# A fused spectral and 3x3 convolution block on eight cores: VectorE's step in another order, column fills and one copy on other engines

## The chip, the cores and the metric

The kernel runs on all 8 cores of one Trainium2 chip. Each core computes 2 of the 16 images. The metric is the device time of the slowest core in microseconds (us). All times below are of that kind, or of one profiled execution on its slowest core (core 2), where positions are microseconds from the start of the span.

## The reference

The first layer transforms x by a 2D Hartley transform, keeps 20 x 20 modes, mixes channels with w1, transforms back, blurs along all four axes and sets the middle columns to zero. The second layer is a residual block of two 3x3 convolutions:

```
y = dht_2d(out_ht) / (H * W)
y = gaussian_smoothing_4d(y)
y = y * mask                            # columns with |freq| > 0.25 are zero
out = _bn(y, bn0...)
out = _conv3x3(out, w1)
out = _bn(out, bn1...)
out = _prelu(out, prelu1_a)
out = _conv3x3(out, w2)
out = _bn(out, bn2...)
out = out + y
out = _prelu(out, prelu2_a)
```

Because the middle columns of y are zero, columns 36 to 93 of the output are all equal to column 35: they need no convolution, only a copy.

## The kernel before

Up to about 180 us a core streams its share of x and the mixing weights from HBM and computes the kept modes. From there to about 330 us it computes the residual block for image 0 and then image 1, and the last 16 us are the store of image 1.

The residual block is cut into 9 groups of columns for each image; step n = 9 * image + group runs from 0 to 17. A group has four pairs of columns. All engines run the same list of steps, each with its own order inside a step, and meet on semaphores. In step n:

- TensorE (`conv2`, `lift_rows`, `turn_z`, lines 1088 to 1151) computes the second convolution of group n as a sum of products with split weights and values (high and low parts); in the same step it lifts rows for group n + 4. In image 0 it also does the first convolution of image 1 (`conv1`, line 1076).
- ScalarE (`step`) takes the products to `m12` (L592), makes the negative part `neg1` of group n + 4 (L551), takes `zt`, writes three of the four column pieces of group n - 1 into `obuf` (`columns`, L557), and makes the high part `v_hi` of group n + 3 (`hi`, L581). For every third group it writes the first column pair a second time at slot 12 (L583), since groups overlap by one pair there.
- GpSimd makes sums and differences `pq` of `m12` (`sums_and_differences`, L374 and L375), and three of four parts of `v_f` for group n + 4 (`transform`, L364 and L366).
- VectorE makes the low part `v_lo` of group n + 2 (`lo`, L821, and every third time the repeated column, L823), the activation `act_f` of group n + 4 (`prelu1`, L810) and its pair sums (L814), then the sum `y2` (`sum2`, L841), the last activation `y3` (`final_sum`, L851) and the fourth column piece of the same group n (`columns`, L857).

So the list on VectorE is lo, prelu1 with pair sums, sum2, final_sum, columns, and three of these read what the operation just ahead of them has written: L814 reads `act_f` of L810, L851 reads `y2` of L841, L857 reads `y3` of L851. In image 1, where nothing is left to lift, `lo` runs one group further ahead.

The equal middle columns of image 0 are filled in four parts of 16 rows once its columns are written: two on ScalarE (`fill`, L567) in step 10 and two on VectorE (L926). Those of image 1 are filled by ScalarE, one part in each of steps 11 to 14 (`fill_last`, L574). SyncE stores image 0 part by part, and SyncE and ScalarE's queue store the two halves of image 1 when its last columns are written.

Of the kernel before, what the change touches and what calls it, by code (L numbers as in the profile page):

```python
# [67 lines left out]
G = 9  # L68
# [28 lines left out]
FILL = 4  # L97

SCATTERED_BY_ACT, SCATTERED_BY_DVE = ((0, 0), (0, 1), (1, 0)), ((1, 1),)

# [10 lines left out]
def conv_seq_kernel(nc, x, wmix, wconv, pcol, prow, fwd, f2tab, cblur, ytab, lift, rowfun, ident, out):  # L113
    with ExitStack() as ctx:
# [135 lines left out]
        act_zeroed = sem("act_zeroed")  # L250
        y3_ready = sem("y3_ready")
        cols_out = [sem(f"cols_out_{e}") for e in ("act", "dve")]
        mid_ready = [sem(f"mid_ready_{e}") for e in ("act", "dve")]
        stored = [sem(f"stored{s}") for s in range(B)]
        last_mid_ready = sem("last_mid_ready")

# [48 lines left out]
        @block.sync  # L305
        def _(sp):
            def load(n):

                src = x[n] if n < NX else wmix[:, (n - NX) * XL:(n - NX + 1) * XL]
                for h in range(XS):  # L310
                    part = slice(h * XL // XS, (h + 1) * XL // XS)
                    if n >= XR:

                        sp.wait_ge(x_lo_ready, XS * (n - XR) + h + 1)
                    sp.dma_start(ring[:, n % XR, part], src[:, part]).then_inc(x_in[n % XR][h], 16)

            sp.dma_start(fwd_sb[:, :], fwd).then_inc(fwd_in, 16)
            sp.dma_start(ident_sb[:, :], ident).then_inc(ident_in, 16)
            for n in range(NX):
                load(n)  # L320
            for dst, src in ((pcol_sb[:, :], pcol), (prow_sb[:, :, :], prow)):
                sp.dma_start(dst, src).then_inc(norm_in, 16)
            sp.dma_start(f2_sb[:, :], f2tab).then_inc(f2_in, 16)
            for n in range(NX, NX + WCUT):
                load(n)
            for dst, src in ((w_f[:, :, :, :], wconv), (rowfun_sb[:, :, :], rowfun)):
                sp.dma_start(dst, src).then_inc(prep_in, 16)
            for dst, src in ((cblur_sb[:, :], cblur), (ytab_sb[:, :], ytab), (lift_sb[:, :], lift)):
                sp.dma_start(dst, src).then_inc(consts_in, 16)


            for written in cols_out:
                sp.wait_ge(written, G)
            for part in range(FILL):
                sp.wait_ge(mid_ready[part // (FILL // 2)], part % (FILL // 2) + 1)
                rows = slice(part * C // FILL, (part + 1) * C // FILL)
                for t in range(2):
                    store_rows(sp, 0, t, rows)

            sp.wait_ge(last_mid_ready, FILL)  # L340
            for written in cols_out:
                sp.wait_ge(written, G * B)
            for part in range(FILL):
                store_rows(sp, B - 1, 0, slice(part * C // FILL, (part + 1) * C // FILL))
            for b, count in enumerate((2 * FILL, 2 * FILL)):
                sp.wait_ge(stored[b], 16 * count)

        @block.gpsimd
        def _(pool):
# [79 lines left out]
            def yt_rest(t):  # L429
# [3 lines left out]
                yt_second_part(pool, t).then_inc(yt_lo_by_pool, 1)  # L433
                pool.wait_ge(yt_lo_by_pool, t)

            for j in range(LA, B * G + LA):
                sums_and_differences(j - LA)
                if j < B * G:
                    transform(j)
                done = min(j + 1, B * G)  # L440
                if j in POOL_YT_AT:
                    yt_rest(POOL_YT_AT[j])

        @block.scalar
        def _(act):
# [107 lines left out]
            def columns(n):  # L553

                act.wait_ge(y3_ready, n + 1)
                for dst, src, sign in column_pieces(n, SCATTERED_BY_ACT):
                    last = act.activation(dst, src, ACT.Copy, scale=sign)  # L557
                last.then_inc(cols_out[0], 1)

            def fill():  # L560


                for written in cols_out:
                    act.wait_ge(written, G)
                for part in range(FILL // 2):
                    rows = slice(part * C // FILL, (part + 1) * C // FILL)
                    act.activation(obuf[:, 0, rows, MID0:MID1], obuf[:, 0, rows, MID0 - 1:MID0].to_broadcast(  # L567
                        [128, C // FILL, MID1 - MID0]), ACT.Copy).then_inc(mid_ready[0], 1)

            def fill_last(part):  # L570


                rows = slice(part * C // FILL, (part + 1) * C // FILL)
                act.activation(obuf[:, B - 1, rows, MID0:MID1], obuf[:, 0, rows, MID0 - 1:MID0].to_broadcast(  # L574
                    [128, C // FILL, MID1 - MID0]), ACT.Copy).then_inc(last_mid_ready, 1)

            def hi(b, j):
                act.wait_ge(v_ready, G * b + j + 1)
# [7 lines left out]
            def step(b, g, more):  # L586
                if g >= 0:
                    act.wait_ge(m12_full, G * b + g + 1)
                    if G * b + g > 0:

                        act.wait_ge(pq_ready, G * b + g)
                    act.activation(m12[:, :, :, :], bank[:, B_BANK, :].rearrange("p (e s h) -> p e s h", e=4, s=2),  # L592
                                   ACT.Copy).then_inc(m12_out, 1)
                if g + LA < more:
                    neg_lift(b, g + LA)
                if g + LA + 1 < more:
                    zt_evac(b, g + LA + 1)
                if G * b + g > 0 and g >= 0:
                    columns(G * b + g - 1)
                if G * b + g == G * (B - 1) + 1:  # L600
                    fill()
                if 2 <= G * b + g - G * (B - 1) < 2 + FILL:
                    fill_last(G * b + g - G * (B - 1) - 2)
                if 0 <= g + HI < more:
                    if g >= 0:

                        act.wait_ge(conv_full, G * b + g + 1)
                        if G * b + g == 0:
                            act.wait_ge(kept, 1)
                    hi(b, g + HI)  # L610
                if g == 0:
                    yt_split(b, TURN_Y_AT[0])
                elif g in TURN_Y_AT and more > G:
                    yt_split(b + 1, TURN_Y_AT[g])
# [34 lines left out]
        def _(dve):  # L649
# [152 lines left out]
            def prelu1(b, j):  # L802
                n = G * b + j
                dve.wait_ge(neg1_ready, n + 1)
                if n >= AR:
# [4 lines left out]
                dve.scalar_tensor_tensor(a[:, :, 1:1 + N], neg1[:, :].rearrange("p (e h) -> p e h", e=4), C1,  # L810
                                         bank[:, Z1_BANK, :].rearrange("p (e h) -> p e h", e=4),
                                         ALU.mult, ALU.add).then_inc(act_ready, 1)
                dve.wait_ge(act_ready, n + 1)
                dve.tensor_tensor(v_f[:, n % AR, :, 1, :], a[:, :, 1:1 + N:2], a[:, :, 2:2 + N:2],  # L814
                                  ALU.add).then_inc(v1_ready, 1)

            def lo(b, j):
                n = G * b + j
                dve.wait_ge(v_hi_ready, n + 1)
                at = 4 * (j % 3)  # L820
                last = dve.tensor_tensor(v_lo[:, at:at + 4], v_f[:, n % AR], v_hi[:, at:at + 4].bitcast(F32), ALU.subtract)  # L821
                if j % 3 == 0:
                    last = dve.tensor_tensor(v_lo[:, VS], v_f[:, n % AR, 0], v_hi[:, VS].bitcast(F32), ALU.subtract)  # L823
                last.then_inc(v_lo_ready, 1)

            def yt_evac(b, t):
# [26 lines left out]
            def columns(b, g):  # L853

                dve.wait_ge(y3_ready, G * b + g + 1)
                for dst, src, sign in column_pieces(G * b + g, SCATTERED_BY_DVE):
                    last = dve.tensor_scalar(dst, src, sign, None, ALU.mult)  # L857
                last.then_inc(cols_out[1], 1)

            def step(b, g, more):  # L860

                lifted = g + LA >= more
                if 0 <= g + LO + lifted < more:
                    lo(b, g + LO + lifted)
                if g in (0, G):
                    yt_evac(b + g // G, TURN_Y_AT[0])
                elif g in TURN_Y_AT and more > G:
                    yt_evac(b + 1, TURN_Y_AT[g])
                if g + LA < more:
                    prelu1(b, g + LA)  # L870
                    if g + LA + 1 == more:
                        lo(b, g + LO + 1)
                if g in YT_REST_AT and more > G:
                    yt_rest(b, YT_REST_AT[g])
                elif g == G - 1 and more > G:
                    yt_rest(b + 1, 0)
                if g >= 0:
                    sum2(b, g)
                    final_sum(b, g)
                    columns(b, g)  # L880

            yin_evac(range(1, YIN_FIRST, 2))
            yr_evac(0, range(3))
# [29 lines left out]
            for g in range(1, G):  # L913
# [3 lines left out]
                    dve.tensor_copy(v_lo[:, VS], v_lo[:, VS + 1])  # L917
                    dve.tensor_copy(v_hi[:, VS], v_hi[:, VS + 1]).then_inc(wrapped, 1)
                step(1, g, G)
                if g == 1:  # L920

                    for written in cols_out:
                        dve.wait_ge(written, G)
                    for part in range(FILL // 2, FILL):
                        rows = slice(part * C // FILL, (part + 1) * C // FILL)
                        dve.tensor_copy(obuf[:, 0, rows, MID0:MID1], obuf[:, 0, rows, MID0 - 1:MID0].to_broadcast(  # L926
                            [128, C // FILL, MID1 - MID0])).then_inc(mid_ready[1], 1)

        @block.tensor
        def _(pe):  # L930
# [185 lines left out]
            def conv2(b, g, more, part):  # L1116
# [42 lines left out]

                if g + 1 < more:  # L1160
                    pe.wait_ge(v_lo_ready, G * b + g + 2)
                else:
                    pe.wait_ge(wrapped, 1)
                products((1, 2), 1).then_inc(m12_full, 1)
# [155 lines left out]
```

## Time and profile before

| | us |
|---|---|
| median of 3 runs | 348.09 |
| lowest and highest run | 347.91, 348.64 |
| the profiled execution's own time | 348.05 |
| its span on core 2, the slowest | 346.5 |

| engine | busy us in the span | share |
|---|---|---|
| TensorE matmul | 294.0 | 85% |
| VectorE | 244.9 | 71% |
| ScalarE | 217.9 | 63% |
| GpSimd | 102.7 | 30% |

A timeline row gives the start of an instruction in the span, its duration, engine, line, operation, what it writes and reads with shapes, and in brackets the time that the engine was idle ahead of it and what ended that. On VectorE the next instruction can start before the one ahead of it has ended, so the distance of two starts is a better price of an instruction than its duration.

### The profile page before, as it was taken

To read this page: it belongs to the slowest core of one execution; us is meant where nothing else is said; L and a number is where in the kernel's file an instruction comes from. 1 tells how busy PE (TensorE), PEld (TensorE's weight loads), DVE (VectorE), ACT (ScalarE), POOL (GpSimd) and SP (SyncE) were. 2 spreads that over 40 slices of the span, in tenths; PEclk is the share of its full clock that TensorE was granted. 3 is DMA by queue.
4 is the path that set the end of the run, shared out by engine and by line. 5 is a ranking of instruction groups with operands and counts; after the bars stand their busy time and mean duration, and the time that the engine had idled before them with its cause. 6 is when DMAs were issued, how large, how long until landed. Compare 5 with 4: busy or idle time off the path is not lost.

```text
span 346.5 us, 6900 instructions; the slowest of 8 cores (344.2 to 346.5 us)
## 1 busy us (share of the span) xinstructions
PE 294.0 (85%) x2322; PEld 282.4 (81%) x2322; DVE 244.9 (71%) x356; ACT 217.9 (63%) x317; POOL 102.7 (30%) x116
## 2 busy tenths in 40 slices
PE   0899997999998999999988989999999978896400
PEld 0799897999998989899977879989999967796300
DVE  0588785788897888465556289999977799976500
ACT  2676675777667775100036587979887998956700
POOL 8000000000000000042880266447734566662300
PEclk9999998999999999999999999999999999988955
DMA  5999999999999999993000000000000009500087
GB/s 147 330 329 336 321 343 344 313 339 345 335 329 343 318 345 302 349 322 108 1 3 0 1 2 0 2 3 1 2 0 2 1 18 289 183 0 0 3 225 259
DMA packets 13402, 59.70 MB, mean 172 GB/s; under 512 B 1724, under 2 KB 2488, under 8 KB 12344
## 3 DMA queue, kind: packets, MB, share of 16 engines
q1 hardware_dynamic: 13048, 57.16, 50.0%
q10 hardware_dynamic: 320, 2.10, 1.9%
q8 instruction: 20, 0.33, 0.4%
q14 instruction: 14, 0.11, 0.2%
HBM read 50.87 MB, written 8.39 MB: 171 GB/s over the span
## 4 chain that ended last, share of the span: by engine, by line
PE 37%; DMA 24%; DVE 18%; ACT 7%; issue 6%; POOL 1%; SPq 1%; DVEq 1%; POOLq 0%; ACTq 0%
DMA ring<-in_x_dram 24%; PE bank L963 7%; PE bank L1076 7%; PE bank L1000 6%; DVE v_lo L821 5%; PE bank L1126 4%; PE bank L969 3%; PE bank L983 3%; DVE x_lo L713 2%; ACT obuf L557 2%; DVE y L851 2%; PE bank L1112 2%; DVE act_f L810 2%; ACT x_hi L463 2%; DVE y L841 2%
## 5 line engine op out<-in xcount | busy, mean ns | idle before, releaser
L713 DVE TENSOR_TENSOR x_lo<-ring,x_hi 128x1280 fp32r<-128x1280 f32 x64 | 94.5, 1487 | 16.8 <-ACT x_hi L463 15.8
L463 ACT ACTIVATE x_hi<-ring 128x1280 fp32r<-128x1280 f32 x64 | 81.4, 1274 | 37.1 <-DMA ring<-in_x_dram 36.2
L963 PE MATMUL bank<-x_hi,fwd_split 128*80 128x256 f32 x640 | 85.8, 286 | 15.5 <-ACT x_hi L463 15.1
L963 PEld LDWEIGHTS bank<-x_hi,fwd_split 128*80 128x80 f32 x640 | 78.2, 152 | 18.9 <-issue 18.7
L1126 PE MATMUL bank<-v_hi,w_hi 128*128 128x256 f32 x144 | 43.9, 305 | 9.6 <-DVE v_lo L823 4.2
L557 ACT ACTIVATE obuf<-y,coef 64x256 f32<-64x256 f32 (+2 forms) x60 | 41.8, 696 | 8.6 <-DVE y L851 8.0
L969 PE MATMUL bank<-x_lo,fwd_split 128*80 128x256 f32 x320 | 44.8, 287 | 0.0
L278 POOL TENSOR_TENSOR xx<-hbuf 64x40 f32<-64x40 f32 (+1 forms) x8 | 2.7, 340 | 141.6 <-ACT hbuf L473 138.7
L1126 PE MATMUL bank<-v_lo,w_hi 128*128 128x256 f32 x144 | 41.6, 289 | 0.0
L1126 PE MATMUL bank<-v_hi,w_lo 128*128 128x256 f32 x144 | 41.6, 289 | 0.0
L969 PEld LDWEIGHTS bank<-x_lo,fwd_split 128*80 128x80 f32 x320 | 37.9, 150 | 0.0
L1126 PEld LDWEIGHTS bank<-v_hi,w_hi 128*128 128x128 f32 x144 | 28.5, 198 | 11.1 <-issue 10.8
L364 POOL TENSOR_TENSOR v_f<-act_f 128x512 f32<-128x512 f32 x18 | 22.3, 1240 | 39.1 <-DVE act_f L810 39.1
L821 DVE TENSOR_TENSOR v_lo<-v_f,v_hi 128x1024 fp32r<-128x1024 f32 x18 | 27.6, 1531 | 4.3 <-ACT v_hi L581 4.1
L1126 PEld LDWEIGHTS bank<-v_lo,w_hi 128*128 128x128 f32 x144 | 28.6, 198 | 0.2
L1126 PEld LDWEIGHTS bank<-v_hi,w_lo 128*128 128x128 f32 x144 | 28.5, 198 | 0.0
L374 POOL TENSOR_TENSOR pq<-m 128x256 f32<-128x256 f32 x18 | 16.8, 933 | 30.5 <-ACT m L592 23.3
L702 DVE COPY tbuf<-bank 128x160 f32<-128x160 f32 x32 | 14.4, 449 | 12.3 <-PE bank L944 12.3
L1000 PE MATMUL bank<-xx,ring 128*128 128x112 f32 x200 | 22.5, 275 | 0.0
L810 DVE SCALAR_TENSOR_TENSOR act_f<-neg,coef,bank 128x512 f32<-128x512 f32 x18 | 13.3, 739 | 13.0 <-ACT neg L551 13.0
L1000 PEld LDWEIGHTS bank<-xx,ring 128*128 128x128 f32 x200 | 22.4, 192 | 0.0
L581 ACT ACTIVATE v_hi<-v_f 128x1024 fp32r<-128x1024 f32 x18 | 19.0, 1056 | 2.8 <-PE bank L1151 1.6
(128 smaller groups left out, 500.3 us busy)
## 6 DMA issues: line engine op xcount, KB each, us to landing
ring<-in_x_dram SPq DMA_DIRECT2D x64, 640.0 KB, 16.6
ring<-in_wmix_dram SPq DMA_DIRECT2D x10, 640.0 KB, 19.6
out_dram<-obuf SPq DMA_DIRECT2D x12, 512.0 KB, 5.9
out_dram<-obuf ACTq DMA_DIRECT2D x4, 512.0 KB, 11.0
w_f<-in_wconv_dram SPq DMA_DIRECT2D x1, 768.0 KB
f_sb<-in_f2tab_dram SPq DMA_DIRECT2D x1, 487.0 KB, 18.7
prow_sb<-in_prow_dram SPq DMA_DIRECT2D x1, 320.0 KB, 17.7
fwd_sb<-in_fwd_dram SPq DMA_DIRECT2D x1, 220.0 KB, 2.8
```

The source lines that it names most:

```text
L364: pool.tensor_tensor(v[:, :, 0:4:3, :], a[:, :, 0:N].rearrange("p e (h s) -> p e s h", s=2), a[:, :, 2:2 + N].rearrange("p e (h s) -> p e ...
L463: act.activation(x_hi[:, n % 2, part], ring[:, n % XR, part], ACT.Copy).then_inc(x_hi_ready, 1)
L557: last = act.activation(dst, src, ACT.Copy, scale=sign)
L581: last = act.activation(v_hi[:, at:at + 4], v_f[:, (G * b + j) % AR], ACT.Copy)
L713: dve.tensor_tensor(x_lo[:, n % 2, part], ring[:, n % XR, part], x_hi[:, n % 2, part].bitcast(F32), ALU.subtract).then_inc(x_lo_ready, 1)
L810: dve.scalar_tensor_tensor(a[:, :, 1:1 + N], neg1[:, :].rearrange("p (e h) -> p e h", e=4), C1, bank[:, Z1_BANK, :].rearrange("p (e h) -> ...
L821: last = dve.tensor_tensor(v_lo[:, at:at + 4], v_f[:, n % AR], v_hi[:, at:at + 4].bitcast(F32), ALU.subtract)
L963: pe.matmul(full, fwd_split[:, t, i * NF:i * NF + BF], x_hi[:, n % 2, i * XW:(i + 1) * XW], start=i + t == 0, stop=False)
L969: last = pe.matmul(full, fwd_split[:, 0, i * NF:i * NF + BF], x_lo[:, n % 2, i * XW:(i + 1) * XW], start=False, stop=i == BI - 1)
L1000: last = pe.matmul(flat[:, at:at + MIX_WIDE], ring[:, n % XR, m * 128:(m + 1) * 128], xx[cut][:, x_at:x_at + MIX_WIDE], start=True, stop=True)
L1076: last = pe.matmul(bank[:, z_bank(b, n), 0:12 * NP], w[:, 2 * kh + t, :], v[:, 12 * k + t:12 * k + t + 12, :], start=m == 0, stop=m == len ...
L1126: last = pe.matmul(halves[m], w[:, 2 * m + t, :], v[:, at:at + 4, m, :], start=t == 0 and k == 0 and m == ms[0], stop=t == 1 and k == 2 an ...
```

## The change

VectorE's step becomes: lo, prelu1 (without its pair sums), columns of the step before, sum2, pair sums, final_sum. The last group's columns follow after the loop. `lo` keeps one distance (n + 2) in all steps. The repeated column of `v_lo` is no longer computed on VectorE but copied by ScalarE from slot 0 (`repeat_lo`), and TensorE waits for that copy with a semaphore of its own (`v_lo_repeated`). All eight fills go to GpSimd, one in each of steps 9 to 16, between its sums and its transform; the first of them waits until both engines have written image 0's columns. The last group's four column pieces are shared two and two, and SyncE's store of image 1's first half then waits for ScalarE's pieces alone.

```diff
+SCATTERED_LAST_BY_ACT, SCATTERED_LAST_BY_DVE = ((0, 0), (0, 1)), ((1, 0), (1, 1))
 # SyncE
-            for written in cols_out:
-                sp.wait_ge(written, G)
             for part in range(FILL):
-                sp.wait_ge(mid_ready[part // (FILL // 2)], part % (FILL // 2) + 1)
+                sp.wait_ge(mid_ready, part + 1)
...
             sp.wait_ge(last_mid_ready, FILL)
-            for written in cols_out:
-                sp.wait_ge(written, G * B)
+            sp.wait_ge(cols_out[0], G * B)
 # GpSimd
+            def fill(b, part):
+                if (b, part) == (0, 0):
+                    for written in cols_out:
+                        pool.wait_ge(written, G)
+                rows = slice(part * C // FILL, (part + 1) * C // FILL)
+                pool.tensor_copy(obuf[:, b, rows, MID0:MID1], obuf[:, 0, rows, MID0 - 1:MID0].to_broadcast(
+                    [128, C // FILL, MID1 - MID0])).then_inc(last_mid_ready if b else mid_ready, 1)
             for j in range(LA, B * G + LA):
                 sums_and_differences(j - LA)
+                if 0 <= j - LA - G < 2 * FILL:
+                    fill((j - LA - G) // FILL, (j - LA - G) % FILL)
                 if j < B * G:
                     transform(j)
 # ScalarE: fill() and fill_last() are gone
+            def repeat_lo(n):
+                act.wait_ge(v_lo_ready, n + 1)
+                act.activation(v_lo[:, VS], v_lo[:, 0].bitcast(F32), ACT.Copy).then_inc(v_lo_repeated, 1)
...
                     columns(G * b + g - 1)
+                if g > 0 and (g + 2) % 3 == 0 and g + 2 < more:
+                    repeat_lo(G * b + g + 2)
                 if 0 <= g + HI < more:
 # VectorE
-                if j % 3 == 0:
-                    last = dve.tensor_tensor(v_lo[:, VS], v_f[:, n % AR, 0], v_hi[:, VS].bitcast(F32), ALU.subtract)
...
             def step(b, g, more):
-                lifted = g + LA >= more
-                if 0 <= g + LO + lifted < more:
-                    lo(b, g + LO + lifted)
+                if 0 <= g + LO < more:
+                    lo(b, g + LO)
...
                 if g + LA < more:
                     prelu1(b, g + LA)
-                    if g + LA + 1 == more:
-                        lo(b, g + LO + 1)
...
+                if g > 0:
+                    columns(b, g - 1)
                 if g >= 0:
                     sum2(b, g)
+                if g + LA < more:
+                    pair_sums(b, g + LA)
+                if g >= 0:
                     final_sum(b, g)
-                    columns(b, g)
...
                 step(1, g, G)
-                if g == 1:
-                    ...
+            columns(B - 1, G - 1)
 # TensorE
                     pe.wait_ge(v_lo_ready, G * b + g + 2)
+                    if g % 3 == 2:
+                        pe.wait_ge(v_lo_repeated, 3 * b + g // 3 + 1)
```

## Rows read from the trace of the kernel before

**Rows 1.** Windows: stretch, length, busy us (count) of PE, PEld, DVE, ACT, POOL; clock, DMA

```profile
228.00:268.00 40.00, 39.73 (x286) 37.55 (x287) 33.22 (x46) 34.18 (x58) 21.59 (x22) 1.00 0.01 2
268.00:310.00 42.00, 35.36 (x276) 34.47 (x276) 37.73 (x44) 35.48 (x55) 28.70 (x28) 0.96 0.34 101
310.00:330.00 20.00, 11.28 (x77) 10.61 (x75) 10.49 (x15) 14.48 (x21) 4.83 (x6) 0.87 0.00 1
```

**Rows 2.** Timeline of TensorE: its three early waits, and step 9's last products

```profile
205.22 1.13 PE L1112 MATMUL bank<-lift_sb,zt 126*128 126x128 f32 x8 [0.66 <-DVE act_f L810]
...
207.74 0.36 PE L1126 MATMUL bank<-v_hi,w_hi 128*128 128x256 f32 x1 [0.25 <-DVE v_lo L821]
...
228.27 0.46 PE L1076 MATMUL bank<-u_hi,w_hi 128*128 128x504 f32 x1 [0.79 <-DVE u_lo L799]
...
276.12 0.38 PE L1151 MATMUL bank<-rowfun_sb,yt 126*128 126x128 f32 x2
```

**Rows 3.** Chain of work that ended last: start, us, what

```profile
283.93 0.86 DVE v_lo L823
...
288.91 1.51 DVE obuf L926 x2
```

**Rows 4.** Timeline of VectorE: one step with GpSimd mostly quiet

```profile
254.68 0.75 DVE L810 SCALAR_TENSOR_TENSOR act_f<-neg,coef,bank 128x512 f32<-128x512 f32 x1 [1.14 <-ACT neg L551]
255.53 0.43 DVE L814 TENSOR_TENSOR v_f<-act_f 128x256 f32<-128x256 f32 x1
256.52 0.69 DVE L841 TENSOR_TENSOR y<-pq,bank 128x512 f32<-128x512 f32 x1 [0.56 <-PE bank L1151]
257.45 0.75 DVE L851 SCALAR_TENSOR_TENSOR y<-y,pcol_sb 128x512 f32<-128x512 f32 x1 [0.24 <-DVE y L841]
258.31 0.46 DVE L857 TENSOR_SCALAR obuf<-y,coef 64x256 f32<-64x256 f32 x1
258.81 1.23 DVE L821 TENSOR_TENSOR v_lo<-v_f,v_hi 128x1024 fp32r<-128x1024 f32 x1
259.95 0.42 DVE L823 TENSOR_TENSOR v_lo<-v_f,v_hi 128x256 fp32r<-128x256 f32 x1
```

**Rows 5.** Timeline of VectorE in image 1: sum2 of steps 9 and 13, lo

```profile
278.58 0.68 DVE L841 TENSOR_TENSOR y<-pq,bank 128x512 f32<-128x512 f32 x1
...
304.94 2.07 DVE L821 TENSOR_TENSOR v_lo<-v_f,v_hi 128x1024 fp32r<-128x1024 f32 x1
306.94 0.68 DVE L841 TENSOR_TENSOR y<-pq,bank 128x512 f32<-128x512 f32 x1
```

**Rows 6.** Timeline of GpSimd: two one-input operations, transform, sums

```profile
172.90 1.49 POOL L413 TENSOR_SCALAR w_g<-w_g 128x512 f32<-128x512 f32 x1 [0.16 <-POOL w_g L412]
...
176.39 1.04 POOL L416 CAST w_hi<-w_g 128x1024 fp32r<-128x1024 f32 x1
...
304.70 1.24 POOL L364 TENSOR_TENSOR v_f<-act_f 128x512 f32<-128x512 f32 x1 [0.27 <-DVE act_f L810]
305.89 1.59 POOL L366 TENSOR_TENSOR v_f<-act_f 128x256 f32<-128x256 f32 x1
...
320.51 0.74 POOL L374 TENSOR_TENSOR pq<-m 128x256 f32<-128x256 f32 x1 [2.62 <-ACT m L592]
321.21 0.80 POOL L375 TENSOR_TENSOR pq<-m 128x256 f32<-128x256 f32 x1
```

**Rows 7.** Timeline of ScalarE: repeated column, a late step, last columns, the store

```profile
299.00 0.40 ACT L583 ACTIVATE v_hi<-v_f 128x256 fp32r<-128x256 f32 x1
...
309.13 2.86 ACT L557 ACTIVATE obuf<-y,coef 64x64 f32<-64x64 f32 x6 [2.97 <-DVE y L851]
312.02 0.98 ACT L574 ACTIVATE obuf<-obuf 128x928 f32<-128x928 f32 x1
...
327.33 2.18 ACT L557 ACTIVATE obuf<-y,coef 64x256 f32<-64x256 f32 x3 [1.09 <-DVE y L851]
...
329.65 6.46 ACTq L302 DMA_DIRECT2D out_dram<-obuf  x4
```

## Prediction before the run

> **What bounds the kernel now.** I read the windows first, cut where the work changes. From 228 to 268 us (steps 2 to 7) TensorE is busy 39.73 of 40 us, so VectorE, whatever its order, can give nothing there. From 268 to 310 (steps 8 to 13) TensorE is busy only 35.36 of 42 and VectorE 37.73: TensorE's idle 6.6 us is the most that this stretch can give. From 310 to 330 no engine reaches 15 of 20 us: a chain of hand-overs sets the pace [rows 1]. What follows 329.65 is the store of image 1, some 17 us that the change leaves alone [rows 7].
>
> Then TensorE's timeline from 200 to 228: three waits, 0.66, 0.25 and 0.79 us, all for VectorE [rows 2]. They pass straight on to all that follows, as TensorE is full after them. Then the chain that ended last: between 282 and 309 it stays on VectorE almost without a break, with the repeated column (0.86 us; of its two rows one stands) and the two fills (1.51 us) in it [rows 3]. Behind 309 it changes between VectorE, ScalarE and GpSimd.
>
> VectorE's own rows show what an order costs. L814 starts 0.10 us after the end of L810, which it reads (254.68 + 0.75 = 255.43 against 255.53), L851 0.24 after L841, L857 0.11 after L851. L823, which reads nothing of L821, starts 0.09 before its end. L821 behind L857 starts 0.04 after it, though it reads nothing of it [rows 4]: both neighbours of the half-height columns seem not to overlap with them.
>
> Last, VectorE and GpSimd block each other. At 304.94 L821 takes 2.07 us and not 1.23: GpSimd's L364 had started at 304.70 and ended at 305.94, and L821 ended 1.07 after that, at 307.01. L366 was due at 305.89, and ended at 307.48, 0.47 after L821 [rows 4 to 6]. So one instruction holds something that the other lacks, for its whole length. VectorE's operations that read PSUM (L841) keep 0.68 or 0.69 us in both surroundings [rows 4, 5].
>
> **The change part by part.** The sum is made against the profiled execution's 348.05 us, 0.04 under the median.
>
> *Order of VectorE's step.* Before, the gaps of a step are +0.10, -0.09 (L814 to L841), +0.24, +0.11, +0.04 and -0.09 (lo to prelu1), +0.31 in all. After, lo to prelu1, sum2 to pair sums, pair sums to final_sum and final_sum to lo are free of the dependence at -0.09; the two neighbours of columns stay at +0.04 by the row of L857. That is -0.28, so 0.6 us a step is saved [rows 4]. The Trainium skill (VectorE: DVE Perf Modes, The DRAIN you can't avoid) speaks against this: the pipeline flush separates any two operations, and semaphores between them cost nothing, so that a new order would give nothing. The rows disagree, as L823 starts before L821 has ended.
>
> *Early waits.* In steps -4 to -1 pair sums still follow prelu1, so only L823 (0.42 alone) goes; steps 0 and 1 also save their gaps. VectorE is ahead of TensorE's three waits by 0.4 + 2 x 0.6 = 1.6 us at the third. TensorE can get back at most 0.66 + 0.25 + 0.79 = 1.70, at least the two waits that lie behind L823, 0.91 [rows 2, 4]. I take the middle: -1.3.
>
> *Image 1 up to sum2 of step 9.* From 268 TensorE no longer covers VectorE. Columns and pair sums leave the front of sum2 or lose their gaps: at least the 0.6 of one step. At most 2.1, since TensorE's products for step 9, which sum2 adds, end at 276.12 + 0.38 = 276.50, and sum2 started at 278.58. Middle: -1.3 [rows 2, 4, 5].
>
> *Steps 9 to 13.* Before, sum2 goes from 278.58 to 306.94: 28.36 us, 7.09 a step [rows 5]. VectorE loses 0.6 a step, L823 twice and both fills; its own operations then come to under 4 us a step. What remains is the blocking. GpSimd's step is 1.50 for sums (320.51 to 322.01), 1.24 + 0.47 for transform, and now a fill. The trace of before has no fill on GpSimd; the nearest row is the CAST of 1024 columns, 1.04 us, so 928 columns take 0.95; the far one is the TENSOR_SCALAR, 1.49 for 512, which gives 2.7. A fill moves data and computes nothing, so I take the CAST's 0.95 [rows 6]. GpSimd's step is then 4.16. VectorE's blocking part is each duration less the 0.16 by which 1.07 is under 1.23: 1.07 + 0.27 + 0.59 + 0.30 = 2.23. Done strictly one after the other, a step takes 6.39 and four take 25.6; GpSimd's two `yt_lo` in them, of transform's size, add 2.5: 28.0, or -0.3 against 28.36. The other end is that nothing collides: then TensorE's 6.6 us of idle time, less the 2.1 of the term above, bound it at -4.5 [rows 1]. Since VectorE's PSUM operations (0.74 + 0.68) run beside GpSimd's, I stay near the first end: -1.0.
>
> *Fills off ScalarE.* Two of 0.98 in step 10, one in each of steps 11 to 14. The chain holds only the last, 0.98 at 312.02, between columns of step 13 and hi of step 17 [rows 7]. The first fill's wait on GpSimd holds transform(13), `yt_lo` and sums(10) behind it. They have a step of slack: hi(13) is due in ScalarE's step 10. SyncE's store of image 0 follows the fills and ends long before image 1's.
>
> *Repeated column on ScalarE.* Five copies at 0.40 (L583's size) [rows 7]. ScalarE now waits for lo(n + 2), with hi(n + 3) queued behind, and TensorE's second half of the products waits for the copy, behind up to 2.9 us of columns. In image 0 it has a whole step of slack. In image 1 it replaces a wait for L823 twice; as TensorE is not last there, I cost it at nothing. Without that cover it is at most 2.86 + 0.40 - 0.86 = 2.4 us at each of two places.
>
> *Tail.* The last columns are three pieces in 2.18; two take 1.45, and VectorE's two of about 0.46 run beside them: -0.73. With the fill, -1.71. Against it: lo(16) and lo(17) come later in VectorE's list, ahead of sum2(14) and sum2(15), and four fills lie between GpSimd's sums; a collision costs 0.95. With it: final_sum(13) comes sooner. From -0.7 (one collision) to -2.7 (none, and 1 us of earlier start); I take -1.7 [rows 4, 6, 7].
>
> Sum: 1.3 + 1.3 + 1.0 + 1.7 = 5.3, so 348.05 - 5.3 = 342.8 us. The ends of the terms give 348.05 - (0.9 + 0.6 + 0.3 + 0.7) = 345.5 and 348.05 - (1.7 + 2.1 + 4.5 + 2.7) = 337.0. The far end needs every term at its best and no collision at all, so I take 339.5 to 345.5 for this case.
>
> **Rivals.**
>
> *Every fill lands on the path.* The blocking is exclusive and in order of arrival, so each of the eight fills can hold VectorE or GpSimd's next sums for its full length. For it: L821's 2.07. Against: GpSimd is busy only 28.70 of 42 us [rows 1, 5]. Savings without fills are 1.3 + 5 x 0.6 + 2 x 0.86 + 1.51 + 0.98 + 0.73 = 9.2, eight fills cost 7.6: 346.4 us. The Trainium skill (SBUF — State Buffer, Who interferes with whom) says the same of the port pair that VectorE and GpSimd share: an exclusive lock held for a whole instruction, taken by two-input VectorE operations against a GpSimd instruction that reads SBUF. The trace agrees: 305.94 + 1.07 = 307.01.
>
> *The order gives nothing.* If the gaps stay under any order, the 5 x 0.6 = 3.0 us in image 1 are not saved: 345.8. Against it: L823's start. It is the skill's rule on the flush, above.
>
> *Slower: the fill is slow on GpSimd.* Its source repeats one element 58 times and its target is cut into 16 rows, while the CAST's operands are dense. At the TENSOR_SCALAR's pace a fill takes 2.7 us, 1.75 more. A step of 9 to 13 then takes 8.14, four with `yt_lo` 35.1, +6.7; in the tail two sums behind a fill give +3.5 - 1.7 = +1.8; the first two terms keep their 2.6. That is +5.9: 354 us. It decides from the point where six fills on the path (four, and two in the tail) eat 5.3 us, a fill of about 1.85 us. Against it: transform, whose operands are strided by two, takes 1.24 for 512 columns, no more for each than the sums' 0.74 for 256 [rows 6].
>
> **How the numbers follow.** Forecast (342.8) 0.60; every fill on the path (346.4) 0.17; the order gives nothing (345.8) 0.06; slow fill (354) 0.13; some wait that I don't see eats the gain (348) 0.04. The range runs from 339.0 to 347.4: it leaves out the slow fill and a little at either side. A measurement tells 0.2%, 0.7 us, from no change. Faster by more than that: the forecast, the order's rival and most of the first, 0.80; same 0.06; slower 0.14.
>
> **What would show it.** TensorE's three early waits gone or under 0.3 us. In steps 9 to 13 sum2 to sum2 about 6.8 us a step, with VectorE's operations lengthened beside the fills; a fill near 0.95 us. L841 followed by pair sums without a gap. The last ScalarE columns two pieces, about 1.45 us. The forecast is wrong if a fill takes over 1.8 us, if TensorE waits for the repeated column and its products then come last, or if VectorE's step of image 1 stays at 7 us.

## The result and the profile after

The changed kernel takes 342.42 us (median of 5 runs, 341.70 to 343.38) against 348.20 for the kernel before in the same comparison: a ratio of 0.9831, 95% interval 0.9812 to 0.9849. The slowest core's span went from 346.5 to 341.1 us. The forecast was 342.8. Ratios leave out the few executions in which the cores of one die ran at a lower clock and took some per cent longer.

To see where the time went I cut each core's timeline at six positions: the first product of image 0's first convolution (about 186 us), the first product of image 1's (about 228), the start of sum2 in steps 9, 13 and 17, and the issue of the store on ScalarE's queue. Each number below is the median over the 8 cores of one profiled execution, from one position to the next; "all" runs from the first to the last.

| kernel | early | to sum2(9) | steps 9 to 13 | steps 13 to 17 | end | all |
|---|---|---|---|---|---|---|
| before | 41.66 | 50.31 | 28.36 | 18.58 | 4.09 | 143.00 |
| changed | 40.25 | 48.37 | 26.62 | 18.11 | 3.36 | 136.72 |
| difference | -1.41 | -1.94 | -1.74 | -0.47 | -0.73 | -6.28 |

The load ahead of the first position differs by 0.2 us and more between executions, which is not the change's. In stages that an edit doesn't reach the positions repeat to 0.1 us: "early" is 40.22 to 40.26 in the changed kernel and all seven variants of it that keep VectorE's order and the repeated column. In steps 13 to 17 they repeat less well: 0.36 us there belongs to no edit (the run with three pieces and one, below, which also shows what it goes with). "Undone" below means that one part of the change is taken back and the rest stays; a positive number is time added to the changed kernel's stage.

The windows of the changed kernel (core 6), with the columns of [rows 1]:

```profile
227.00:266.00 39.00, 39.00 (x281) 36.80 (x281) 30.11 (x42) 35.22 (x60) 19.76 (x23) 1.00 0.01 1
266.00:308.00 42.00, 36.14 (x285) 35.27 (x284) 36.66 (x41) 33.99 (x56) 36.13 (x34) 0.96 0.42 102
```

TensorE is still full in image 0, and of its three early waits [rows 2] two are gone; the third, for `v_lo`, is still 0.24 us. In the middle stretch GpSimd, 28.70 of 42 us before, is now busy for 36.13, time in which it is blocked included. Its idle time lies almost all ahead of the first fill: from 277.00 to 302.20 us it is busy for 24.38 of 25.20. The chain of work that ended last has left VectorE there [rows 3] and runs on GpSimd:

```profile
285.63 1.06 POOL v_f L365
286.69 1.67 POOL pq L373
...
289.00 1.13 POOL obuf L442
...
291.29 1.06 POOL v_f L365
```

From one L365 to the next it is 5.66 us. That is one of the shorter steps: measured from its sum2 to the next, a step takes 8.20, 5.62, 5.66 and 7.15 us in steps 9 to 12 (medians over the cores), 6.66 on average, where it was 7.09 before [rows 5]. VectorE's timeline in the same step (against [rows 4]):

```profile
287.69 0.73 DVE L808 SCALAR_TENSOR_TENSOR act_f<-neg,coef,bank 128x512 f32<-128x512 f32 x1
288.46 0.85 DVE L857 TENSOR_SCALAR obuf<-y,coef 64x256 f32<-64x256 f32 x1
289.34 0.69 DVE L841 TENSOR_TENSOR y<-pq,bank 128x512 f32<-128x512 f32 x1
289.95 0.46 DVE L816 TENSOR_TENSOR v_f<-act_f 128x256 f32<-128x256 f32 x1
290.34 1.54 DVE L851 SCALAR_TENSOR_TENSOR y<-y,pcol_sb 128x512 f32<-128x512 f32 x1
291.80 1.63 DVE L823 TENSOR_TENSOR v_lo<-v_f,v_hi 128x1024 fp32r<-128x1024 f32 x1
```

L816 starts 0.08 before L841 ends, L823 0.08 before L851 ends. Columns (L857) overlap with neither neighbour: +0.04 ahead, +0.03 behind. The Trainium skill (VectorE: DVE Perf Modes, Two Vector instructions with no wait between them) has a rule for such a place: an operation whose input or output starts in another group of 32 partitions than the last one read or written in that memory is held until all operations before it have ended. The trace agrees: the columns lie in the upper 64 partitions, the operations on either side start at partition 0, and the two gaps are +0.04 and +0.03 where the others are -0.08. L851 and L823 take 1.54 and 1.63 instead of 0.75 and 1.23, each beside an instruction of GpSimd's transform. ScalarE's end (against [rows 7]):

```profile
322.76 1.45 ACT L568 ACTIVATE obuf<-y,coef 64x256 f32<-64x256 f32 x2 [1.02 <-DVE y L851]
```

### The profile page after: what moved, and what is told of

It reads as the page before. It is cut to its first block, busy times and chain, and to the rows that moved or that the text cites. A ratio compares the mean times of both kernels' runs of the same rounds, so it can differ in the third digit from the quotient of the medians.

```text
span 341.1 us, 6904 instructions; the slowest of 8 cores (338.4 to 341.1 us)
## 1 busy us (share of the span) xinstructions
PE 291.4 (85%) x2322; PEld 279.3 (82%) x2322; DVE 241.7 (71%) x349; ACT 213.1 (62%) x315; POOL 110.7 (32%) x124
## 4 chain that ended last, share of the span: by engine, by line
PE 37%; DMA 30%; POOL 7%; DVE 7%; ACT 6%; issue 6%; SPq 2%; DVEq 0%; ACTq 0%; POOLq 0%
DMA ring<-in_x_dram 30%; PE bank L1120 7%; PE bank L994 7%; PE bank L1070 7%; PE bank L1038 3%; PE bank L1106 3%; PE bank L977 3%; DVE x_lo L711 3%; ACT x_hi L474 2%; PE bank L957 2%; ACT obuf L568 2%; POOL v_f L365 2%; PE bank L1145 2%; SPq L317 2%; PE bank L1082 1%
## 5 line engine op out<-in xcount | busy, mean ns | idle before, releaser
L1120 PE MATMUL bank<-v_hi,w_hi 128*128 128x256 f32 x144 | 42.9, 298 | 9.1 <-DVE v_lo L823 5.5
L1120 PE MATMUL bank<-v_hi,w_lo 128*128 128x256 f32 x144 | 40.7, 282 | 0.0
L1120 PE MATMUL bank<-v_lo,w_hi 128*128 128x256 f32 x144 | 40.6, 282 | 0.0
L1120 PEld LDWEIGHTS bank<-v_hi,w_hi 128*128 128x128 f32 x144 | 27.5, 191 | 10.5 <-issue 10.3
L823 DVE TENSOR_TENSOR v_lo<-v_f,v_hi 128x1024 fp32r<-128x1024 f32 x18 | 26.8, 1491 | 1.4 <-ACT v_hi L581 1.0
L1120 PEld LDWEIGHTS bank<-v_lo,w_hi 128*128 128x128 f32 x144 | 27.6, 192 | 0.2
L373 POOL TENSOR_TENSOR pq<-m 128x256 f32<-128x256 f32 x18 | 17.6, 979 | 30.6 <-ACT m L592 30.1
L1120 PEld LDWEIGHTS bank<-v_hi,w_lo 128*128 128x128 f32 x144 | 27.4, 190 | 0.0
```

What stands on the lines that cost most here:

```text
L373: pool.tensor_tensor(pq[:, :, 0], m12[:, :, 0], m12[:, :, 1], ALU.add)
L1120: last = pe.matmul(halves[m], w[:, 2 * m + t, :], v[:, at:at + 4, m, :], start=t == 0 and k == 0 and m == ms[0], stop=t == 1 and k == 2 an ...
```

## The experiments

Seven runs undo, double or shift one part of the changed kernel, two put one part alone into the kernel before, two try a better place for the fills. Ratios are against the kernel before.

**VectorE's old order in the changed kernel.**

```diff
                     prelu1(b, g + LA)
+                    pair_sums(b, g + LA)
...
-                if g > 0:
-                    columns(b, g - 1)
                 if g >= 0:
                     sum2(b, g)
-                if g + LA < more:
-                    pair_sums(b, g + LA)
-                if g >= 0:
                     final_sum(b, g)
+                    columns(b, g)
```

> The changed kernel with VectorE's old order alone: pair sums right behind prelu1, and sum2, final_sum and columns of the same step behind each other; fills, repeated column and last scatter stay as changed. Theory (the order saves 0.6 us in each step that TensorE doesn't cover, five in image 1, and some of the early waits come back): 342.4 + 3.0 + 0.6 = 346 us, range 345 to 347, with L841 to L851 again 0.24 us apart. Rival 1 (the order gives nothing, the gaps stay under any order): 342.4 us, within 0.7. Rival 2 (the blocking between VectorE and GpSimd sets the step, so that VectorE's gaps are hidden in GpSimd's turns): 343 us, under 0.5 us a step.

Ratio 0.9881 (0.9856 to 0.9906), "all" 138.25, +1.53: early +0.60, to sum2(9) +1.98, steps 9 to 13 -1.22, later +0.22. The gap from L841 to L851 is back (VectorE's timeline):

```profile
292.46 1.20 DVE L851 SCALAR_TENSOR_TENSOR y<-y,pcol_sb 128x512 f32<-128x512 f32 x1 [0.24 <-DVE y L841]
```

So the order is worth 1.5 us here, not 3.6: the theory's size is a miss, and the first rival (no gain at all) is out. It gains 2.6 us ahead of sum2 of step 9 and gives 1.2 back in steps 9 to 13. Nearly all of that lies in step 9, which takes 8.20 us in the changed kernel and 7.04 with the old order. GpSimd's first fill has to wait for ScalarE's last columns of image 0 (GpSimd's timeline of the changed kernel):

```profile
276.35 1.02 POOL L442 COPY obuf<-obuf 128x928 f32<-128x928 f32 x1 [1.29 <-ACT obuf L568]
```

It starts 49.19 us behind the first product of image 1's first convolution under either order, 0.83 us after sum2 of step 9 in the changed kernel and 1.16 us before it with the old order. So 1.2 us of what VectorE has gained by then is waited away. Steps 10 to 12 together take 18.43 us with the new order and 18.37 with the old: there the gaps give nothing, as the second rival says.

**The fills back in their old place** (ScalarE six, VectorE two).

```diff
 # GpSimd
-                if 0 <= j - LA - G < 2 * FILL:
-                    fill((j - LA - G) // FILL, (j - LA - G) % FILL)
 # ScalarE
+                if G * b + g == G * (B - 1) + 1:
+                    fill()
+                if 2 <= G * b + g - G * (B - 1) < 2 + FILL:
+                    fill_last(G * b + g - G * (B - 1) - 2)
 # VectorE, step 10
+                    for part in range(FILL // 2, FILL):
+                        ...
```

> The changed kernel with the eight fills where they were: two on ScalarE and two on VectorE in step 10 for image 0, four on ScalarE in steps 11 to 14 for image 1. Theory (a fill on GpSimd costs the path a part of its 0.95 us, and VectorE's two and ScalarE's last one lay on the path with 1.51 and 0.98): steps 9 to 13 lose 1.51 and win back 1 to 2 us of blocking, the tail loses 0.98 and wins back about 1: 342 to 344 us. Rival (every fill on GpSimd lies on the path in full, 8 x 0.95 = 7.6): 342.4 - 7.6 + 2.5 = 337.3 us.

Ratio 0.9817 (0.9792 to 0.9841), not told from the changed kernel by the time alone; "all" 136.02, -0.70, of it -0.63 in steps 9 to 13. So moving the fills to GpSimd gained nothing; by the positions it cost 0.7, and in steps 13 to 17 it made no difference (18.05 against 18.11). The rival's 337.3 is out too: step 9 takes 5.91 us instead of 8.20, but step 10, in which ScalarE and VectorE now make four fills, takes 8.82 instead of 5.62.

**A second copy beside each fill.**

```diff
+                pool.tensor_copy(spare, obuf[:, 0, rows, MID0 - 1:MID0].to_broadcast(
+                    [128, C // FILL, MID1 - MID0])).then_inc(spare_done, 1)
                 pool.tensor_copy(obuf[:, b, rows, MID0:MID1], ...
```

`spare` is the tile `u`, which is dead by then.

> The changed kernel with a second copy of the size of a fill on GpSimd ahead of each of the eight (it writes a tile that is dead by then). Theory (VectorE and GpSimd block each other, and steps 9 to 13 are their turns one after the other): four copies of 0.95 us lie on the path in full in steps 9 to 13, +3.8, and those of the tail in part, +0 to 2: 346.2 to 348.2 us. Rival (GpSimd still has idle time, 5.9 of 42 us, and hides them): +0 to 1, 342.4 to 343.4 us.

Ratio 1.0016 (0.9995 to 1.0037): the whole gain is gone. "All" 142.84, +6.12: steps 9 to 13 +3.47, steps 13 to 17 +2.68. GpSimd's timeline of the run:

```profile
287.27 0.96 POOL L447 COPY u<-obuf 128x928 f32<-128x928 f32 x1
288.18 0.96 POOL L449 COPY obuf<-obuf 128x928 f32<-128x928 f32 x1
```

A copy takes 0.96 us when nothing blocks it; four cost 3.47, or 0.87 each, in steps 9 to 13, and four cost 2.68, or 0.67 each, behind them, more than the 0 to 2 expected there. The rival counted on 5.9 us of idle time, but GpSimd has almost none between its first fill and sum2 of step 13 (24.38 of 25.20 us busy, above), so there was nothing to hide the copies in. It is full up to 308.00 us (5.80 of 5.80). Behind that it has idle time, and step 14 still takes 1.3 us more; what passes the copies on there was not traced.

**The repeated column back on VectorE.**

```diff
+                if j % 3 == 0:
+                    last = dve.tensor_tensor(v_lo[:, VS], v_f[:, n % AR, 0], v_hi[:, VS].bitcast(F32), ALU.subtract)
                 last.then_inc(v_lo_ready, 1)
 # repeat_lo on ScalarE and TensorE's wait for v_lo_repeated are gone
```

> The changed kernel with the repeated column's low part computed on VectorE again, as part of lo, and no wait of TensorE for a copy. Theory (VectorE's list is what image 1 waits for, TensorE is not last there): two repeated columns of 0.4 to 0.9 us come back into it, and one in the early steps: 342.4 + 1.5 = 343.9 us, range 343 to 345. Rival (the copy on ScalarE is the new bound: TensorE waited up to 2.3 us for it in the changed kernel): undoing it takes that wait away, 340.5 to 342 us.

Ratio 0.9840 (0.9814 to 0.9867); "all" 137.70, +0.98: early +0.75, to sum2(9) +0.44, steps 9 to 13 -0.23. Of TensorE's early waits [rows 2] the first is back in full and the last in part (core 0 of the run):

```profile
204.98 1.13 PE L1100 MATMUL bank<-lift_sb,zt 126*128 126x128 f32 x8 [0.66 <-DVE act_f L800]
...
227.36 0.46 PE L1064 MATMUL bank<-u_hi,w_hi 128*128 128x504 f32 x1 [0.15 <-DVE u_lo L789]
```

So the move to ScalarE pays early, through one L823 of about 0.8 us, and 0.44 us on the way to sum2 of step 9; in steps 9 to 17 it pays nothing (-0.2 in all), and its new wait there costs nothing that shows. The expectation of 1.5 us was too high by half, and the time alone doesn't tell this run from the changed kernel.

**The last columns three and one again.**

```diff
-SCATTERED_LAST_BY_ACT, SCATTERED_LAST_BY_DVE = ((0, 0), (0, 1)), ((1, 0), (1, 1))
+SCATTERED_LAST_BY_ACT, SCATTERED_LAST_BY_DVE = SCATTERED_BY_ACT, SCATTERED_BY_DVE
```

> The changed kernel with the last group's columns shared three and one again. Theory (ScalarE's last pieces are the last work ahead of the store): one piece more, +0.73: 343.1 us, with the store issued 0.7 us later behind the last final_sum. Rival (the store waits for something else, such as VectorE's pieces): 342.4 us.

Ratio 0.9870 (0.9839 to 0.9901). The end takes 4.10 instead of 3.36, +0.74, as expected. Steps 13 to 17, which the edit doesn't reach, took 0.36 more in this execution. That goes with TensorE's granted clock: on four cores it was 0.61 to 0.65 on average in step 15, since it fell to the lower level of 1.2 GHz there, behind a wait of TensorE of 1.9 to 3.0 us, and the step took 3.82 to 4.41 us; on the other four it was 1.00 and the step took 3.10 to 3.12. By its time the run is 1.4 us slower than the changed kernel, more than the edit's 0.74; the times behind that ratio spread from 342.94 to 345.53.

**The two wrapped copies one step later.** TensorE's longest wait in the tail was 3.0 us for `lo` of group 17, behind these copies (0.83 and 0.81 us, blocked).

```diff
-                if g == G - 3:
-                    dve.wait_ge(kept, 1)
-                    ...
                 step(1, g, G)
+                if g == G - 3:
+                    dve.wait_ge(kept, 1)
+                    ...
```

> The changed kernel with the two copies for the wrapped column (VectorE, ahead of lo of group 17) moved behind final_sum of step 15; TensorE needs them one step later. Theory (in the tail TensorE waits for lo of group 17, which stood behind these two copies, 1.5 us as both were blocked by GpSimd; the chain goes on through m12 of step 16): 342.4 - 1.5 = 340.9 us, range 340.4 to 341.8. Rival (ScalarE's columns set the tail, lo is not last there): 342.4 us. Other rival (the copies then block in front of TensorE's last products): 342.4 to 343.4 us.

Ratio 0.9807 (0.9782 to 0.9831); "all" 136.51, steps 13 to 17 17.94, -0.17. By the positions a miss: the wait is not the bound; the time alone doesn't tell the run from the changed kernel. The chain of this run, from hi and m12 of ScalarE, passes GpSimd's sums in its place, the first of them lengthened from 0.73 to 1.69 us while VectorE's `lo` ran (310.02 to 311.24):

```profile
310.14 1.69 POOL pq L373
```

**`lo` one group ahead again in the changed kernel.**

```diff
-                if 0 <= g + LO < more:
-                    lo(b, g + LO)
+                lifted = g + LA >= more
+                if 0 <= g + LO + lifted < more:
+                    lo(b, g + LO + lifted)
...
                     prelu1(b, g + LA)
+                    if g + LA + 1 == more:
+                        lo(b, g + LO + 1)
```

> The changed kernel with lo one group further ahead again in the steps of image 1 that lift nothing (lo of group 16 behind prelu1 of step 13, lo of group 17 at the head of step 14). Theory (VectorE then waits for hi of group 17 at the head of step 14, which ScalarE writes behind the columns of step 13; sum2 of steps 13 and 14 come later, TensorE's wait for lo goes): the two nearly cancel, 341.9 us, range 341.4 to 343. Rival (TensorE's wait of up to 3 us for lo is the bound of the tail): 340 us.

Ratio 0.9926 (0.9899 to 0.9954): 346.23 us against 349.35. The expectation, 341.9 with an end of 343, is a clear miss, and so is the rival's 340; no other undone part costs as much. "All" 139.86, +3.14: steps 9 to 13 +1.97, steps 13 to 17 +1.20. VectorE's timeline of the run, then ScalarE's:

```profile
308.36 1.22 DVE L851 SCALAR_TENSOR_TENSOR y<-y,pcol_sb 128x512 f32<-128x512 f32 x1
313.69 1.23 DVE L823 TENSOR_TENSOR v_lo<-v_f,v_hi 128x1024 fp32r<-128x1024 f32 x1 [4.11 <-ACT v_hi L581]
```

```profile
309.68 2.83 ACT L568 ACTIVATE obuf<-y,coef 64x64 f32<-64x64 f32 x6 [4.35 <-DVE y L851]
312.54 1.06 ACT L581 ACTIVATE v_hi<-v_f 128x1024 fp32r<-128x1024 f32 x1
```

VectorE ends final_sum of step 13 at 309.58; ScalarE can only then write that step's six column pieces, then `hi` of group 17, and VectorE, with `lo` of group 17 at the head of its step 14, stands still for 4.11 us with sum2 of step 14 queued behind. A round of the two engines in which nothing overlaps. The other 2 us arise one step earlier, where `lo` of group 16 stands ahead of sum2 of step 13, as in the kernel before [rows 5]: step 12 takes 9.09 us instead of 7.15.

**`lo` at one distance, alone in the kernel before.** The trace of before has the same wait, in VectorE's timeline:

```profile
314.04 1.23 DVE L821 TENSOR_TENSOR v_lo<-v_f,v_hi 128x1024 fp32r<-128x1024 f32 x1 [4.05 <-ACT v_hi L581]
```

```diff
-                lifted = g + LA >= more
-                if 0 <= g + LO + lifted < more:
-                    lo(b, g + LO + lifted)
+                if 0 <= g + LO < more:
+                    lo(b, g + LO)
...
-                    if g + LA + 1 == more:
-                        lo(b, g + LO + 1)
```

> The kernel before with one edit: lo keeps its distance of two groups in image 1's last steps, instead of running one group further ahead. Theory formed from the run with lo ahead (at the head of step 14 VectorE waits 4.1 us for hi of group 17, which stands on ScalarE behind the columns of step 13, which wait for VectorE's final_sum of step 13; with lo one step later the wait has other work in front of it): 348.3 - 3 = 345.3 us, range 344.3 to 346.5, and no wait of VectorE over 1 us for hi. Rival (the gain needs the new order or the fills' move as well): 347.5 to 349 us.

345.51 us against 348.76, ratio 0.9899 (0.9877 to 0.9921); "all" 139.63, -3.37: steps 9 to 13 -1.99, steps 13 to 17 -1.40. VectorE no longer waits for `hi` in image 1, and sum2 of step 13 stands ahead of `lo` of group 16: step 12 takes 6.64 us instead of 8.64, step 13 4.74 instead of 8.21. TensorE's clock is not the cause: step 13 takes 4.73 to 4.75 us on all cores, on four at a granted clock of 1.00 and on four at 0.64 to 0.72. As expected: this one edit of four lines makes more than half of the whole gain by itself.

**The new order alone in the kernel before.** The edit is the change's in `step` but for `lo`, and columns behind the loop.

> The kernel before with VectorE's new order alone (columns of the step before ahead of sum2, pair sums behind it); lo, fills, repeated column and last scatter as before. Theory formed from the run with the order undone (the order gives 0.6 us in the early steps and 2.0 between the first convolution of image 1 and sum2 of step 9, and nothing in steps 9 to 13, where VectorE and GpSimd take turns): 348.2 - 2.6 = 345.6 us, up to 1.2 more if steps 9 to 13 lose again. Rival 1 (0.6 us in every step, steps 9 to 13 too): 342.6 to 343.2 us. Rival 2 (the order gives nothing): 348.2 us.

347.11 us against 349.35 in this comparison, ratio 0.9931 (0.9911 to 0.9951); "all" 140.12, -2.88: early -0.95, to sum2(9) -1.53, steps 9 to 13 -1.28, steps 13 to 17 +0.89. The size is the theory's (-2.6), not the first rival's (-5 and more), and the second rival is out; its place is not quite the theory's, as steps 9 to 13 gain here. No fill stands on GpSimd in this kernel, so its step 9 has no first fill to wait for ScalarE: it takes 6.36 us, 0.96 less than before. VectorE's waits in the run:

```profile
DVE v_lo L825 <- ACT v_hi L581: 7.1, 2, 4.9
```

The order brings VectorE sooner to the place where it then waits 4.9 us for `hi`, against 4.05 before.

**All fills on ScalarE, ahead of columns**, where ScalarE waited for y3; and **the fills of image 0 there, those of image 1 on GpSimd**.

```diff
+FILLS_AT = {11: ((0, 0),), 12: ((0, 1),), 13: ((0, 2),), 14: ((0, 3), (1, 0), (1, 1)), 15: ((1, 2),), 16: ((1, 3),)}
...
+                for image, part in FILLS_AT.get(G * b + g, ()):
+                    fill(image, part)
                 if G * b + g > 0 and g >= 0:
                     columns(G * b + g - 1)
```

In the second of the two, steps 11 to 14 take one part of image 0 each, and GpSimd keeps its fills of steps 13 to 16.

> The changed kernel with all eight fills on ScalarE, each ahead of columns, where ScalarE waited 0.8 to 2.6 us for y3: one in each of steps 11 to 13, three in step 14, one in each of steps 15 and 16. Theory (a fill on GpSimd costs the path most of its 0.96 us, as eight more cost 6.1; on ScalarE the waits for y3 hide it): -2 to -4 us against the changed kernel: 338.4 to 340.4 us. Rival (ScalarE becomes the bound: its columns then come late, and TensorE waits longer for the repeated column): 341.5 to 343 us, as with the fills in their old place.

> The changed kernel with the four fills of image 0 on ScalarE ahead of columns in steps 11 to 14, and those of image 1 on GpSimd in steps 13 to 16 as in the changed kernel. Theory (the four fills on GpSimd in steps 9 to 12 are those that lie on the path; those of the tail mostly don't): 339 to 340.5 us, within 0.7 of the run with all eight on ScalarE. Rival (the tail's fills block as well, as the tail grew by 2.7 us with eight more): 1.5 to 2.5 us slower than the run with all eight on ScalarE.

All on ScalarE: 340.71 us, ratio 0.9763 (0.9743 to 0.9782), "all" 134.93. Split: 339.56 us, ratio 0.9738 (0.9709 to 0.9768), "all" 133.35. By its ratio the first is 2.4 us under the changed kernel, inside the -2 to -4 expected, and its rival is out. Both take 22.76 us for steps 9 to 13, 3.86 less than the changed kernel and the mirror image of the 3.47 that four more copies cost. They differ in steps 13 to 17: 20.21 with all on ScalarE, where six fills stand in steps 13 to 16, 18.64 split, 18.11 in the changed kernel. So the split run is 1.6 us shorter than the one with all on ScalarE, where within 0.7 was expected and the rival had it slower. Timelines of ScalarE and of VectorE in the split run:

```profile
293.49 0.99 ACT L577 ACTIVATE obuf<-obuf 128x928 f32<-128x928 f32 x1
294.36 2.31 ACT L569 ACTIVATE obuf<-y,coef 64x256 f32<-64x256 f32 x3
```

```profile
289.58 0.69 DVE L852 TENSOR_TENSOR y<-pq,bank 128x512 f32<-128x512 f32 x1 [0.61 <-PE bank L1156]
```

The fill now lies in ScalarE's wait, and sum2 in one of its steps waits for TensorE's products again: VectorE and GpSimd are no longer alone at the bound. The split version has the lowest median of all, 9.2 us under the 348.76 us of the kernel before in the same comparison. Its interval lies clear of the changed kernel's, but not of that of the run with all fills on ScalarE.

## Why the prediction was right, and where not

| term | predicted | measured |
|---|---|---|
| early waits of TensorE | -1.3 | -1.41 |
| up to sum2 of step 9 | -1.3 | -1.94 |
| steps 9 to 13 | -1.0 | -1.74 |
| tail | -1.7 | -0.47 - 0.73 = -1.20 |
| sum | -5.3 | -6.28 |

All four lie within their stated ends, and the time is 0.4 us from the forecast. But for steps 9 to 13 and the tail, half of the sum, that is luck. The changed kernel with `lo` one group ahead again has all of the change but `lo`'s distance: it takes 28.59 us in steps 9 to 13 and 19.31 in steps 13 to 17, where the kernel before takes 28.36 and 18.58. So what the forecast counted on there came out at +0.2 instead of -1.0, and with the end's -0.73 at 0.0 instead of -1.7; a part of the change that it had counted as a cost made up for both.

*Order of VectorE's step.* The gaps went as the rows of before said, the two beside columns too: in the rows of the changed kernel they sum to about -0.24 against +0.31, 0.55 a step saved where 0.59 was forecast. (VectorE's own operations come to 4.0 us a step without blocking, not under 4; the sum doesn't use that.) The rival that the order gives nothing is out: undoing it costs 1.5 us. The flush rule behind that rival was read too strictly. The same section of the Trainium skill (VectorE: DVE Perf Modes, The DRAIN you can't avoid) says that a next operation that is not held starts earlier. The trace agrees: L816 starts 0.08 before L841 ends. What the 0.55 is worth is another matter: 0.60 early and 1.98 up to sum2(9), near the far end of 2.1, of which GpSimd's wait in step 9 takes back 1.16; nothing in steps 10 to 12. The rivals' 5 x 0.6 for image 1 was wrong in that.

*Early waits.* Shown: 0.75 from the repeated column and 0.60 from the order, 1.35 of 1.41. The waits that went are the first and the last, 0.66 and 0.79 us, and not the two behind L823 that the forecast took as certain: the one for `v_lo` stays. L823 was worth more than the 0.42 at which it was taken: in the first of its steps it took 0.83 us, beside GpSimd's transform.

*Steps 9 to 13: the size came from elsewhere.* That VectorE and GpSimd work in turns there was the right mechanism: in a step from 284.00 to 289.60 us VectorE is busy for 5.54 and GpSimd for all of the 5.60 us. The fill's 0.95 was right (0.96 to 1.14 measured), and so was the place near the saturated end: four more copies cost 0.87 each. But the step counts on a shorter list of VectorE and on 1.51 us of fills off its chain. The runs show no gain from either here: the fills' move costs 0.6, the order gives 1.2 back, the repeated column gives nothing (undoing it: -0.23). The whole of the -1.74 is `lo`'s distance, worth 2.0 in this stretch, which the step left out.

*Tail: the step that failed.* "Against it: lo(16) and lo(17) come later in VectorE's list" had the wrong sign. That `lo` keeps its distance is the largest single part of the change: 3.14 us when undone, 3.37 alone, 2.0 of them in steps 9 to 13, where sum2 of step 13 no longer stands behind `lo` of group 16, and 1.2 to 1.4 in the tail, where the wait of 4.05 us goes. The row of that wait was there to be read; I had priced only the fill within ScalarE's part of it. Without the 0.73 of the end the tail fell by only 0.47, so the rest of the change costs 0.7 to 0.9 there. It is not the fills' place: with the fills back, steps 13 to 17 take 18.05 against 18.11, so taking the fill off ScalarE's chain gained nothing, and `lo`'s distance alone takes 17.18 with the fills in that same place. Undoing the order or the repeated column alone doesn't bring it back either (18.33 and 18.14). What it is stays open.

*Repeated column.* Its new wait on TensorE, up to 2.3 us, was costed at nothing in image 1; no run shows a cost there. *Last scatter.* 0.73 predicted, 0.74 measured.

*Rivals.* "Every fill on the path" was nearest to a mechanism: 0.67 to 0.87 of the 0.96 us of one more copy is on the path. It missed as a time, 346.4; its savings left out `lo`'s distance, some 3 us, and counted the order and L823 in image 1, which gave less. The lock that the Trainium skill states (SBUF — State Buffer, Who interferes with whom) has one of the two engines fully blocked until the other's instruction has ended, when VectorE's has two inputs in SBUF and GpSimd's reads SBUF. The trace agrees: GpSimd's L365 ends at 292.35 and VectorE's L823, due at 291.80, ends 1.08 us after that, at 293.43. "The fill is slow" is out: it takes 0.96 us unblocked, where 0.95 was estimated from the CAST.

The five undone parts add up to 1.53 - 0.70 + 0.98 + 1.08 + 3.14 = 6.0 of 6.3 us, of which 0.36 go with the clock. That the sum is near doesn't mean that the parts are independent: the order is worth 1.53 us when undone and 2.88 alone. A price of the fills left out altogether was not tried.

## What to carry to other kernels

An engine whose list waits at its head for another engine that waits for its own last result stands still for the whole round; look for such a pair in the longest waits before pricing single instructions, as one position in a list was the largest single part here. Read an engine's idle time in the very steps to which work is to be added, not in a window around them; where two engines block each other and neither is idle, work is best put on a third engine into a wait that it has anyway. A sum that comes out right can be right by two errors, so undo the parts one by one.

## What was not expected of the hardware

Eight more copies of 0.96 us on an engine that the profile shows at 32% of the span, and at 36 of 42 us in the stretch, cost 6.12 us of 7.7. Both shares mislead by their windows: between the first fill and sum2 of step 13 that engine is busy for 24.38 of 25.20 us, and part of that is time in which it stands blocked by VectorE (L373 takes 1.71 us there instead of 0.73).
